# Adding two expert results per token by accumulating transfers of GpSimd, in place of loads and tensor sums

**Profiler page.** The page is one execution under the profiler, slowest core; times in us unless marked ns, Lnnn a source line. Parts: engine busy times, 40 slices in busy tenths (PEclk is TensorE's granted clock), DMA queues, the critical chain, the costliest instruction groups (busy, mean ns, idle before and its releaser), DMA issues.

```text
span 965.6 us, 15352 instructions
## 1 busy us (share of the span) xinstructions
PE 801.1 (83%) x4343; PEld 622.5 (64%) x4343; DVE 833.2 (86%) x1464; ACT 481.7 (50%) x911; POOL 682.3 (71%) x597
## 2 busy tenths in 40 slices
PE   5587888888879879789795886699999999998950
PEld 2244546456447546455473575599999999998950
DVE  1499999999899899999999997677777777889887
ACT  2645355635554564473562244355555555444745
POOL 3066646645878888888795887578888887898630
PEclk9677796976885986977955758699999999999985
DMA  1495445344455455554542531355222223353345
GB/s 35 133 301 184 150 134 170 137 153 137 144 156 183 147 174 170 160 167 176 167 155 93 172 128 43 88 153 168 78 78 76 79 81 111 111 149 100 84 140 168
DMA packets 97189, 131.20 MB, mean 136 GB/s; under 512 B 11444, under 2 KB 72596, under 8 KB 97108
## 3 DMA queue, kind: packets, MB, share of 16 engines
q1 hardware_dynamic: 84868, 106.88, 36.2%
q0 software_dynamic: 9216, 19.04, 6.0%
q10 hardware_dynamic: 3024, 4.29, 1.5%
HBM read 102.17 MB, written 28.00 MB: 135 GB/s over the span
## 4 chain that ended last, share of the span: by engine, by line
DVE 26%; PE 25%; issue 22%; POOL 16%; ACT 6%; DMA 3%; POOLq 0%; DVEq 0%; ACTq 0%; SPq 0%
DVE state L1201 8%; POOL y_rows L577 7%; DVE ps_b L1192 7%; PE ps_y L681 6%; PE ps_b L702 3%; POOL y_row L570 3%; PE ps_s L633 3%; PE ps_s L646 3%; DMA y_rows<-y_slot,y_row 2%; POOL x_sorted L513 2%; POOL prod L540 2%; ACT decay L964 1%; DVE stats L1460 1%; PE ps_b L843 1%; PE ps_s L714 1%
## 5 line engine op out<-in xcount | busy, mean ns | idle before, releaser
L540 POOL TENSOR_TENSOR prod<-state,c_all 128x1024 f32<-128x1024 f32 x128 | 315.0, 2461 | 159.2 <-DVE state L1201 148.9
L1201 DVE TENSOR_TENSOR_SCAN state<-decay,ps_b 128x1024 f32<-128x1024 f32 x128 | 291.9, 2281 | 2.9
L681 PE MATMUL ps_y<-ident,prod 128*128 128x128 f32 x1024 | 185.8, 340 | 10.8 <-ACT yz L1005 10.8
L681 PEld LDWEIGHTS ps_y<-ident,prod 128*128 128x128 f32 x1024 | 147.4, 175 | 70.7 <-issue 65.5
L577 POOL DMA_INDIRECT y_rows<-y_slot,y_row x144 | 149.9, 1041 | 50.1 <-DVE y_slot L1455 31.3
L964 ACT ACTIVATE decay<-dt,a_dn 128x1024 f32<-128x1024 f32 x128 | 142.3, 1142 | 62.7 <-DVE state L1201 61.3
L1192 DVE TENSOR_TENSOR ps_b<-dtx,ps_b 128x1024 f32<-128x1024 f32 x128 | 155.9, 1218 | 16.3 <-PE ps_b L702 15.8
L702 PE MATMUL ps_b<-bc_split,pick 64*128 64x512 f32 x256 | 119.1, 553 | 52.7 <-DVE state L1201 48.5
L513 POOL DMA_INDIRECT x_sorted<-x_row,place x128 | 130.0, 1016 | 28.9 <-issue 27.9
L1112 ACT ACTIVATE act<-ps_b 128x341 f32<-128x341 f32 x144 | 65.7, 456 | 147.1 <-PE ps_b L845 146.1
L702 PEld LDWEIGHTS ps_b<-bc_split,pick 64*128 64x128 f32 x256 | 48.5, 236 | 111.6 <-DVE state L1201 70.0
(11 more groups left out here) (175 smaller groups left out, 1274.7 us busy)
## 6 DMA issues: line engine op xcount, KB each, us to landing
c_all<-c_rows SPq DMA_DIRECT2D x128, 512.0 KB, 3.8
x_slot<-x_sorted SPq DMA_DIRECT2D x144, 65.0 KB, 1.8
u_in<-in_L_attn_u_dram SPq DMA_DIRECT2D x8, 512.0 KB, 6.0
u_res<-in_L_attn_u_dram SPq DMA_DIRECT2D x8, 512.0 KB, 5.9
x_rows<-x_row SPq DMA_DIRECT2D x8, 512.0 KB, 3.7
y_two<-y_rows SPq DMA_DIRECT2D x4, 1024.0 KB, 5.6
raw<-y_rows SPq DMA_DIRECT2D x4, 1024.0 KB, 6.9
out_dram<-x SPq DMA_DIRECT2D x8, 512.0 KB
```

The source lines that it names most:

```text
L540: nc.gpsimd.tensor_tensor(prod[:, n % RING, :], state[:, n % RING, :], c_all[:, n % C_RING, :], ALU.mult).then_inc(prod_ready, 1)
L681: ins = nc.tensor.matmul(ps_y[:, j * P:(j + 1) * P], prod[:, n % RING, j * P:(j + 1) * P], ident[:], is_transpose=True, start=n == 0 and j ...
L1201: nc.vector.tensor_tensor_scan(state[:, n % RING, :], decay[:, n % RING, :], ps_b[n % 2][:], 0.0, ALU.mult, ALU.add).then_inc(state_ready, 1)
```

**Timings so far.**

- time, median of 3 runs: 961.73 us (959.76 to 963.74)
- profiled execution: 967.33 us, its span 965.6 us
- busy: PE, VectorE, GpSimd, ScalarE: 83%, 86%, 71%, 50% of the span
- granted TensorE clock, mean: 0.828
- `y_two` and `raw` loads from `y_rows`: 8 of 1 MB, median 5.6 and 6.9 us from issue to landing
- `y_rows` scatters of GpSimd: 144, mean 1041 ns

**Computes.**

```python
def _L0_ffn_ref(x, Wg, W1, W2, W3):
    gate_logits = jnp.einsum('bsd,ed->bse', x, Wg)
    top_v, top_i = jax.lax.top_k(gate_logits, TOP_K)          # TOP_K = 2 of 8
    mask = jnp.any(top_i[..., :, None] == jnp.arange(NUM_EXPERTS), axis=-2)
    gating = jax.nn.softmax(jnp.where(mask, gate_logits, -jnp.inf), axis=-1)
    h1 = jnp.einsum('bsd,ehd->bseh', x, W1)                   # hidden 341
    h2 = jnp.einsum('bsd,ehd->bseh', x, W2)
    expert_out = jnp.einsum('bseh,edh->bsed', jax.nn.silu(h1) * h2, W3)
    return jnp.einsum('bsed,bse->bsd', expert_out, gating)

x = L0_attn_u
x = _layernorm(x + _L0_attn_ref(x, ...), axis=-1)
x = _layernorm(x + _L0_ffn_ref(x, ...), axis=-1)
```

**Patch.** For each batch, GpSimd issues two transfers from `y_rows` to `x1` that add what they bring onto what lies there: the first takes the first result of each token, and the second, issued when the first has landed, takes the second. The loads into `y_two` and `raw` and both sums are gone. Batches 0 to 4 are now added while the slots of the second group run (before, 0 to 3), with `MIX_AT` two slots earlier and the statistics eight slots behind it; batches 5 to 7 are added after the last slot, first their three first results, then their three second results. VectorE takes the statistics of batches 3 and 4 ahead of those. The diff, with declarations of buffers and semaphores left out:

```diff
...
-        MIXED = group_of.count(0) - 1
+        MIXED = group_of.count(0)
         FIRST = 16 * len(first_loads)
         WEIGHTS = 16 * (len(act_loads) + len(sp_loads))
 
@@ -312,9 +309,9 @@
 
         def MIX_AT(b):
 
-            return slots[0] + 7 + 8 * b
-
-        PAIR_AT, ADD_AT, STATS_AT = 1, 3, 5
+            return slots[0] + 5 + 8 * b
+
+        SECOND_AT, STATS_AT = 4, 8
         ROOTS = [(0, 2, MIX_AT(1) + STATS_AT + NT + 1), (2, 3, MIX_AT(2) + STATS_AT + NT + 1)]
         ROOT_STEPS = 12
         NORMAL_AT = [ROOTS[0][2] + 8 + NT * b for b in range(2)] + [ROOTS[1][2] + 8]
@@ -429,12 +426,6 @@
                         for sent in scattered[g][b % 2]:
                             sp.wait_ge(sent, scattered_before(b, NT))
 
-            def load_y(b):
-                last = first_slot[group_of[b]] + slots[group_of[b]]
-                for r in range(Y_RING):
-                    wait(sp, y_saved[r], 16 * (-(-(last - r) // Y_RING)))
-                sp.dma_start(y_of(b), y_v[b]).then_inc(y_loaded[b], 16)
-
             def store(b):
                 sp.wait_ge(mix_ready[b], 2 if b == B - 1 else 1)
                 sp.dma_start(out_v[b], x1_of(b)).then_inc(out_stored, 16)
@@ -446,17 +437,11 @@
                 if s == 0:
                     sp.wait_ge(prep_lo, len(preps))
                 load_slot(s, s % X_RING)
-                for b in range(MIXED + 1):
-                    if s == MIX_AT(b):
-                        load_y(b)
-                    if b < EARLY and s == NORMAL_AT[b] + NT + 5:
+                for b in range(EARLY):
+                    if s == NORMAL_AT[b] + NT + 5:
                         store(b)
                         stored.append(b)
-            for b in range(len(stored), EARLY):
-                store(b)
-            for b in range(MIXED + 1, B):
-                load_y(b)
-            for b in range(EARLY, B):
+            for b in range(len(stored), B):
                 store(b)
             sp.wait_ge(out_stored, 16 * B)
 
@@ -577,15 +562,16 @@
                 nc.gpsimd.indirect_dma_start(y_rows[:, :], bass.IndirectOffsetOnAxis(y_row[:, s % ROW_RING:s % ROW_RING + 1], 0),
                                              y_slot[:, i, :], None).then_inc(y_saved[i], 16)
 
-            def pair(b):
-                wait(pool, y_loaded[b], 16)
-                y = y_of(b)
-                nc.gpsimd.tensor_tensor(y[:, :, 1, :], y[:, :, 1, :], y[:, :, 0, :], ALU.add).then_inc(mix_paired, 1)
-
-            def add_rows(b):
-                wait(pool, mix_paired, b + 1)
-                wait(pool, x1_loaded, 16)
-                nc.gpsimd.tensor_tensor(x1_of(b), x1_of(b), y_of(b)[:, :, 1, :], ALU.add).then_inc(mix_added, 1)
+            def add_choice(b, k):
+
+                if k == 0:
+                    last = first_slot[group_of[b]] + slots[group_of[b]]
+                    for r in range(Y_RING):
+                        wait(pool, y_saved[r], 16 * (-(-(last - r) // Y_RING)))
+                    wait(pool, x1_loaded, 16)
+                else:
+                    wait(pool, y_first[b], 16)
+                nc.gpsimd.dma_start(x1_of(b), y_v[b][:, :, k, :], accum_op=ALU.add).then_inc((y_first, y_second)[k][b], 16)
 
             def later_step(s):
 
@@ -612,12 +598,15 @@
                     scatter_y(s - 2)
                 later_step(s)
                 for b in range(MIXED):
-                    if s == MIX_AT(b) + PAIR_AT:
-                        pair(b)
-                    if s == MIX_AT(b) + ADD_AT:
-                        add_rows(b)
+                    if s == MIX_AT(b):
+                        add_choice(b, 0)
+                    if s == MIX_AT(b) + SECOND_AT:
+                        add_choice(b, 1)
             scatter_y(S - 2)
             scatter_y(S - 1)
+            for k in range(2):
+                for b in range(MIXED, B):
+                    add_choice(b, k)
 
         @block.tensor
         def _(pe):
@@ -1150,8 +1139,11 @@
                 nc.scalar.activation(mix_rs[:, b, :], mix_var[:, b, :], ACT.Exp, scale=-0.5).then_inc(mix_rstd, 1)
 
             act.preload_act_table_set(EXP_LN)
+            for b in range(EARLY, MIXED):
+                mix_deviation(b)
             for b in range(EARLY, B):
-                mix_deviation(b)
+                if b >= MIXED:
+                    mix_deviation(b)
                 for j in range(NT if b < B - 1 else NT // 2):
                     mix_normalise(b, j)
 
@@ -1455,7 +1447,7 @@
                 nc.vector.tensor_reduce(y_slot[:, i, :], ps_yo.rearrange("p (i d) -> p d i", i=2), AX.X, ALU.add).then_inc(ys_ready, 1)
 
             def mix_stats_of(b, j):
-                wait(dve, mix_added, b + 1)
+                wait(dve, y_second[b], 16)
                 wait(dve, mix_agg, b * NT)
                 nc.vector.bn_stats(stats[:, j, :], x1[:, b * NT + j, :]).then_inc(mix_stats, 1)
 
@@ -1505,16 +1497,6 @@
                 tile = x1[:, b * NT + j, :]
                 return nc.vector.tensor_scalar(tile, tile, mix_rs[:, b, j:j + 1], mix_off[:, b, j:j + 1], ALU.mult, ALU.add)
 
-            def pair(b):
-                wait(dve, y_loaded[b], 16)
-                y = y_of(b)
-                nc.vector.tensor_tensor(y[:, :, 1, :], y[:, :, 1, :], y[:, :, 0, :], ALU.add).then_inc(mix_paired, 1)
-
-            def add_rows(b):
-                wait(dve, mix_paired, b + 1)
-                wait(dve, x1_loaded, 16)
-                nc.vector.tensor_tensor(x1_of(b), x1_of(b), y_of(b)[:, :, 1, :], ALU.add).then_inc(mix_added, 1)
-
             low_x(0, 0)
 
             def slot(s, r, turn, first, last):
@@ -1550,16 +1532,13 @@
                 for i in range(NT + 1):
                     mix_piece(b, i)
 
-            mix_moments_of(EARLY)
+            for b in range(EARLY, MIXED):
+                mix_moments_of(b)
+            for b in range(EARLY, MIXED):
+                mix_offset(b)
             for b in range(MIXED, B):
-                pair(b)
-                if b != MIXED + 1:
-                    mix_offset(b - 1)
-                add_rows(b)
                 mix_moments_of(b)
-                if b == MIXED:
-                    mix_offset(b)
-            mix_offset(B - 1)
+                mix_offset(b)
             for j in range(NT // 2, NT):
                 ins = normalise_tile(B - 1, j)
             ins.then_inc(mix_ready[B - 1], 1)
```

More of the change, by code:

```diff
@@ L205, in build @@
         x1 = sb("x1", [P, B * NT, D])
-        BH = B // 2 * NT
-        y_two = [sb("y_two", [P, BH, 2, D]), raw[:, 0:2 * BH, :].rearrange("p (n k) d -> p n k d", k=2)]
         mix_moments = sb("mix_moments", [P, B, NT, 2])
@@ L245, in build @@
         x1_loaded = sem("x1_loaded")
-        y_loaded = [sem(f"y_loaded{i}") for i in range(B)]
-        mix_paired, mix_added = sem("mix_paired"), sem("mix_added")
+        y_first = [sem(f"y_first{i}") for i in range(B)]
+        y_second = [sem(f"y_second{i}") for i in range(B)]
         mix_stats, mix_agg, mix_rstd, mix_off_ready = sem("mix_stats"), sem("mix_agg"), sem("mix_rstd"), sem("mix_off_ready")
@@ L273, in build @@
         y_v = y_rows[0:DUMP].rearrange("(b n p k) d -> b p n k d", p=P, n=NT, k=2)
-        y_of = lambda b: y_two[b * 2 // B][:, b % (B // 2) * NT:(b % (B // 2) + 1) * NT, :, :]
         x1_of = lambda b: x1[:, b * NT:(b + 1) * NT, :]
```

**Forecast.** TensorE was taken to pace the slots and VectorE the tail; six accumulating transfers end at 935 + 18 + 2 = 955 us instead of 956.1, then the same 9.5 us follow, saving 1 us: 961 us, range 951 to 987.

**Outcome.** The kernel now needs 0.56% more time.

The changed kernel takes 971.64 us (median of 20 runs, 960.50 to 974.63) against 963.77 us for the kernel before in the same 20 rounds (959.11 to 969.99). The ratio is 1.0056, 95% interval 1.0032 to 1.0079, so about 5.4 us slower (3.1 to 7.6). The medians lie 7.9 us apart and the means 5.7 us (969.7 and 964.0); the text goes by the ratio and its interval.

What follows compares the result with a forecast made beforehand.

Steps and rivals of the forecast that it cites:

- GpSimd's issuing at 5 us a transfer: Slots and tail: writing 1024 row descriptors costs GpSimd 5 us, slots end about 10 us late, about 983 us; slower 0.39.
- the sums of 9.7 us on four batches: Tail: VectorE spends 1.19 + 1.23 us of sums on each of four batches; the change takes these 9.7 us away.
- an accumulating transfer takes twice the time of a plain one: Tail: it must also read its destination, so an estimated 3 us per 512 KB transfer, 18 us for six.
- the last batch is therefore summed 18 + 2 us after the scatters have landed: Tail: 935 + 18 + 2 of latency puts the last batch's sum at 955 us instead of 956.1, saving 1 us.
- the same 9.5 us: End of the tail: statistics, normalisation and store of the last batch take 9.5 us, as before the change.
- at the full rate of plain transfers the change saves about 7 us: Tail: if the six transfers ran at the plain loads' rate, about 350 GB/s, the saving is about 7 us, not 1.
- GpSimd has room for ten transfers beside the slots: Slots, 812 to 925 us: ten accumulating transfers may cost GpSimd about 40 us, 4 us each, before delaying the slots.

**Why the prediction was wrong.**

It forecast 961 us, about 1 us less than before. The kernel became 0.56% slower (interval 0.32% to 0.79%), about 5.4 us. The prediction did give "slower by over 0.5%" its largest chance, 0.39, but for another reason, GpSimd's issuing at 5 us a transfer, which did not come (1.7 us each beside the slots, a median of 1.6 us in the tail).

The main cause: in the tail VectorE's sums were replaced by six accumulating transfers of 512 KB which run at 162 to 185 GB/s, where the plain loads ran at 350, and which share the DMA engines with two stores; VectorE waits for them. VectorE's busy time after the last scatter fell from 26.0 to 16.8 us, but its idle time rose from 7.0 to 23.1, and that tail from 33.0 to 39.9 us. With the same sixteen transfers made plain copies, so that nothing is added, the tail was 31.1 us and the kernel took 958.8 us, ratio 0.9963 (0.9932 to 0.9995).

- That the sums of 9.7 us on four batches go from VectorE's tail: right, 9.2 us less work there.
- That an accumulating transfer takes twice the time of a plain one, 18 us for six: right in size; with no store beside them the six took 19.0 us from first packet to last, at 167 to 183 GB/s. As plain copies from the same engine they ran at about 300 GB/s, and another plain load of 512-byte rows from DRAM into SBUF reached 345. The reason given, that the destination is read as well, fits (twice 175 is 350) but was not measured by itself.
- That the last batch is therefore summed 18 + 2 us after the scatters have landed, 1 us earlier than before, and that the same 9.5 us follow (9.9 did): this is the step that failed. By that sum the last batch's statistics begin 22.4 us after the last scatter starts (955 - 932.6); they began 30.1 us after it (960.05 - 929.97), 7.7 us later. Two things were missing. First, the sum gave the DMA engines to the six transfers alone, but the stores of batches 3 and 4 pass through the same engines, and the last transfer landed at 28.5 us instead of 22.4. With those stores held back until it had landed, it landed at 24.4 us and the tail was 36.4 us, 3.5 us less; the 2.0 us that remain of that landing are a first packet 1.0 us later than summed and 19.0 us of transfer instead of 18. Second, the sum followed the last transfer alone and not the work queued behind the first complete batch: batch 5 was whole 22.0 us after the last scatter (18.5 without the stores), and two batches of 4.05 us stood ahead of the last one, which was 1.6 us more than the last transfer's landing asked for (2.2 without the stores). Plain loads did not show this, as their batches were there before VectorE came to them.
- That at the full rate of plain transfers the change saves about 7 us: this missed by the same omission. With plain copies at about 300 GB/s the tail was 31.1 us, only 1.9 us less than before: batch 5 was whole 13.1 us after the last scatter, and three batches and the end, 17.9 us, stood behind it. The changed kernel is the same sum with another start: 22.0 + 17.9 = 39.9 us.
- Bringing batch 5's second transfer forward did not help: VectorE began 4.4 us earlier, then waited again, and the tail was 39.7 us. The last transfer landed 28.4 us after the last scatter instead of 28.5. The volume at that rate, with the stores in it, sets the end; an order could give back 1.6 us at most.
- That GpSimd has room for ten transfers beside the slots: right, each cost it 1.72 us, not the 5 us of the bad case. What was missing is that the slots gained. From the first scatter to the last the kernel before takes 302.6 us and the changed one 299.7. With loads and sums put back in the tail alone it is 299.8, and over all five traces without GpSimd's sums it is 298.4 to 300.1.
- Why the sums held the slots: VectorE waited 2.9 us in its order for them, and two of its small instructions with two inputs in SBUF stretched from 0.16 to 1.58 us until GpSimd's sum ended. TensorE lost 1.2 us behind the first and 2.0 us behind the second. With the statistics put two slots later in the kernel before, the first kind of wait was gone, the second grew to 2.73 us, and the stretch was 303.1 us. That it was the sums, and not the 1 MB loads that left with them, is read from these waits; no run separates the two. The Trainium skill, page "SBUF — State Buffer", section "Who interferes with whom", says that a VectorE instruction with two SBUF inputs contends with a GpSimd instruction that reads SBUF; the trace agrees, by those 2.73 us, which end 0.04 us after GpSimd's sum.

The sum of the traces is -2.9 + 6.9 = +4.0 us, within the 3.1 to 7.6 of the ratio. Open is whether the small packets (about 505 bytes, 3.6 KB for the plain copies) have a share in the halved rate; the 345 GB/s of a plain load in such packets says that they do not halve it by themselves. Nearly closed is why the kernel with the tail put back measured 0.9987 (0.9959 to 1.0015), when its trace shows a gain of 4.5 us, 0.47%. Its executions have 2.0 us outside the span where the kernel before has 1.7, so that 4.2 us remain, 0.44%, at the very edge of the interval.

**What to carry to other kernels.**

Adding by transfer takes a sum off a compute engine and charges the DMA engines about twice for the same bytes. Use it where other work hides it: beside the slots, where the DMA engines went from 39% to 73% busy, it cost nothing, and 2.9 us came free. At the end of a kernel count the first complete batch, the stores that share the engines, and what is still serial behind it, not only the last byte. If GpSimd does large sums in SBUF beside a paced pipeline, look for short VectorE instructions with two SBUF inputs that suddenly last as long as the sum.

**What the runs showed that I had not expected.**

- GpSimd is busy 1717 ns with an accumulating transfer of 1024 rows of 512 bytes beside the slots, and 958 ns on average with the same transfer as a plain copy in the same place, which goes in packets of 3.6 KB.
- A VectorE instruction on 16 elements a partition lasted 2.73 us instead of 0.16 while GpSimd summed two SBUF tiles.
- The small `y_row` instruction of GpSimd rose from 302 to 450 ns on average in the changed kernel, 23.4 us for 52, and cost the slots nothing.
